# Products with C taken two tiles at a time in the first scan of a gated SSM and mixture-of-experts kernel

### What is the reference?

```python
def step(state, xs):
    d_t, B_t, C_t, u_t = xs
    dA = jnp.exp(d_t[..., None] * A)
    state = state * dA + (d_t * u_t)[..., None] * B_t[:, None, :]
    y_t = jnp.einsum('ben,bn->be', state, C_t)
    return (state, y_t)
...
y = y + D[None, :, None] * u
y = y * jax.nn.silu(z)
...
x = x + jnp.tanh(g_xattn[0]) * _L0_xattn_ref(...)
x = x + jnp.tanh(g_ffn[0]) * _L0_ffn_ref(_layernorm(x, axis=-1), ...)
```

### What does the change do?

In batch 0 VectorE multiplies two neighbouring ring slots by C in one operation of 2 x 512 columns, C being read twice by a broadcast. The pair T - 2, T - 1 comes after the scan of T for even T, and the last pair after the loop. The pair is signalled as two products at once. ScalarE's, GpSimd's and TensorE's programs are as they were.

```diff
@@ -1548,6 +1548,17 @@
                 dve.wait_ge(dve_scan, 64 * nb + T + 1)
                 dve.wait_ge(act_c, NS * nb + T // 4 + 1)
                 tt_(w, w, c_bank(nb)[:], ALU.mult).then_inc(dve_p, 1)
+
+            def c_mult_pair(T):
+                w = ring_0[:, T % NRING_0:T % NRING_0 + 2]
+                dve.wait_ge(dve_scan, T + 2)
+                dve.wait_ge(act_c, T // 4 + 1)
+                tt_(w, w, c_bank(0)[:].unsqueeze(1).broadcast_to([P, 2, L]), ALU.mult).then_inc(dve_p, 2)
+
+            def steps_0(T):
+                scan(0, T)
+                if T >= 2 and T % 2 == 0:
+                    c_mult_pair(T - 2)
 
             def steps(nb, Ts):
                 for T in Ts:
@@ -1902,12 +1913,12 @@
             gq_split(0)
             softplus_0(1)
             for T in range(64):
-                steps(0, (T,))
+                steps_0(T)
                 if T % 10 == 1:
                     gq_split(T // 10 + 1)
                 if T in (10, 14, 18, 22):
                     gate_z(0, (T - 10) // 4)
-            c_mult(0, 63)
+            c_mult_pair(62)
             gated(0)
             add_ssm(0)
             variances(1)
```

### Where does the old version spend its time?

One profiled execution on the slowest core, in us unless ns is written; L12 is line 12 of the kernel. 1 busy time (PEld: TensorE's weight loads), 2 busy tenths in 40 slices (PEclk: granted clock), 3 DMA queues, 4 the chain that ended last, 5 costly groups with the idle time before them and its releaser, 6 DMA issues.

```text
span 1653.3 us, 19443 instructions
## 1 busy us (share of the span) xinstructions
PE 1540.5 (93%) x6728; PEld 1134.7 (69%) x6728; DVE 1167.1 (71%) x1635; ACT 657.1 (40%) x1035; POOL 733.0 (44%) x536
## 2 busy tenths in 40 slices
PE   4778699798888999999999999999999999999999
PEld 3434387566666677767777777777777777777776
DVE  7899864798999867587988755788898653333333
ACT  5655343544454434443444344434543321111111
POOL 3489410598888801077778301377787000000000
PEclk8899899999989999999999999999999999999999
DMA  7698537698887674765667445577765456456652
GB/s 267 225 332 313 204 129 245 201 303 295 270 285 275 244 258 173 249 213 207 212 230 246 186 166 187 183 281 230 264 220 177 172 197 215 164 205 209 218 189 80
DMA packets 118929, 368.59 MB, mean 223 GB/s; under 512 B 21072, under 2 KB 48720, under 8 KB 103600
## 3 DMA queue, kind: packets, MB, share of 16 engines
q1 hardware_dynamic: 109360, 333.54, 57.9%
q10 hardware_dynamic: 9472, 33.82, 6.1%
HBM read 297.78 MB, written 68.16 MB: 221 GB/s over the span
## 4 chain that ended last, share of the span: by engine, by line
PE 60%; DVE 18%; ACT 6%; issue 6%; POOL 4%; DMA 4%; SPq 1%; ACTq 0%; DVEq 0%; POOLq 0%
PE b_g L773 14%; PE b_u L773 13%; PE b_u L865 8%; DVE ring L1544 4%; PE b_q L865 4%; PE b_g L865 4%; PE b_q L819 3%; PE b_g L837 3%; DVE ring L1550 3%; POOL ring L1443 2%; PE b_g L804 2%; DVE tt L1518 2%; DMA qat<-scr_qa 2%; PE b_g L797 1%; DVE z L1518 1%
## 5 line engine op out<-in xcount | busy, mean ns | idle before, releaser
L1443 POOL TENSOR_TENSOR ring<-du,rep 128x512 f32<-128x512 f32 x256 | 344.9, 1356 | 128.4 <-DVE du L1622 88.6
L773 PE MATMUL b_g<-xnb,gm 128*128 128x512 f32 (+1 forms) x1440 | 357.0, 396 | 0.9 <-DVE xnb L1521 0.9
L773 PE MATMUL b_u<-xnb,gm 128*128 128x512 f32 (+1 forms) x1440 | 349.7, 392 | 0.6 <-DVE xx L1518 0.6
L1452 POOL TENSOR_TENSOR yx<-yx,ring 128x512 f32<-128x512 f32 x192 | 262.3, 1366 | 128.5 <-DVE ring L1550 127.8
L1544 DVE TENSOR_TENSOR_SCAN ring<-b_a,ring 128x512 f32<-128x512 f32 x256 | 310.5, 1213 | 7.4 <-ACT b_a L1012 5.8
L773 PEld LDWEIGHTS b_g<-xnb,gm 128*128 128x128 f32 (+1 forms) x1440 | 251.7, 179 | 91.1 <-issue 26.7
L773 PEld LDWEIGHTS b_u<-xnb,gm 128*128 128x128 f32 (+1 forms) x1440 | 257.0, 179 | 73.1 <-DVE xx L1518 1.7
L1012 ACT ACTIVATE b_a<-delta,a_neg 128x512 f32<-128x512 f32 x256 | 173.3, 680 | 100.2 <-DVE ring L1544 100.2
L1518 DVE SCALAR_TENSOR_TENSOR tt<-tt,b_g 128x512 f32<-128x512 f32 (+1 forms) x120 | 82.0, 683 | 185.7 <-ACT tt L1012 185.4
L865 PE MATMUL b_u<-dwt,hhl 128*128 128x512 f32 (+1 forms) x720 | 191.6, 395 | 0.6 <-issue 0.5
L1012 ACT ACTIVATE tt<-b_g 128x512 f32<-128x512 f32 (+1 forms) x120 | 71.2, 593 | 267.1 <-PE b_u L804 236.2
(11 more groups left out here) (249 smaller groups left out, 2087.6 us busy)
## 6 DMA issues: line engine op xcount, KB each, us to landing
gm<-scr_gm SPq DMA_DIRECT2D x64, 1024.0 KB, 9.3
dwt<-scr_dw SPq DMA_DIRECT2D x32, 1536.0 KB, 6.4
rep<-bc_d ACTq DMA_DIRECT2D x64, 512.0 KB, 6.3
gm<-scr_gm SPq DMA_DIRECT2D x32, 768.0 KB, 4.5
scr_gm<-gm SPq DMA_DIRECT2D x20, 1024.0 KB, 7.8
dqt<-scr_dq SPq DMA_DIRECT2D x25, 640.0 KB, 8.4
qat<-scr_qa SPq DMA_DIRECT2D x25, 512.0 KB, 9.9
raw<-in_gu SPq DMA_DIRECT2D x16, 704.0 KB, 8.0
```

Of the source, the lines that this page charges most:

```text
L773: i = mm(out_b[0:IW[m], :], w, v, start=(n == 0), stop=(n == 11 and not is_routed(s)))
L1443: v.tensor_tensor(ring_at(nb, T), du[:, T % 4, :], rep[:, N % NREP, 0], ALU.mult).then_inc(pool_dbu, 1)
L1452: v.tensor_tensor(yd, yd, ring[:, T % NRING], ALU.add).then_inc(pool_y, 1)
```

### How long did it take before?

| what | value |
| --- | --- |
| median of 3 runs | 1655.06 us (1654.1 to 1660.03) |
| profiled execution, its time | 1655.15 us |
| its span | 1653.3 us |
| mean granted TensorE clock | 0.977 |
| PE busy | 1540.5 us (93%) |
| DVE (VectorE) busy | 1167.1 us (71%) |
| ACT (ScalarE) busy | 657.1 us (40%) |
| POOL (GpSimd) busy | 733.0 us (44%) |

### What was predicted before the run?

VectorE was taken to set the pace of the first scan, so a microsecond there is one at the end. Terms 3.6 + 1.7 + 1 + 0.6 - 0.5 - 1.5 gave about +5 us, from 1655 to 1660 us, range 1653.5 to 1666.

### Faster or slower?

Change in run time: +0.72%.

The changed kernel takes 1669.08 us (median of 6 runs, 1665.92 to 1673.03) against 1656.9 us for the kernel before (6 runs, 1654.1 to 1660.03). The ratio is 1.0072 with a 95% interval of 1.0058 to 1.0086: 12.2 us, slower by over 0.5%. The profiled execution took 1668.64 us, its span 1666.8 us.

The account below looks back on a forecast made before the run.

Parts of the forecast that it names:

- VectorE saves 0.5 us, 2 us at most: First scan's products: a pair holds VectorE about 1.145 us against 1.16 us for two singles, 0.5 us saved in all.
- The second of two neighbouring scans (tiles 4n+2) waits for the exponential behind the copy: First scan: without a product between, 0.24 us at 15 places, 3.6 us; weight casts at five add 1.7 us.
- TensorE gets its tiles in twos: 1 us: First scan: tiles reach TensorE later by up to a scan, delaying mask products ScalarE rounds for the splits, 1 us lost.
- Waits fall where GpSimd is the limit anyway: -1.5 us: First scan: part of the new waits falls where GpSimd is the limit anyway, taking about 1.5 us off the loss.
- The end of the scan: +0.6 us: Scan's end: both products and accumulations come together, where one accumulation ran under the last product, 0.6 us lost.

### Why was the prediction wrong?

**What caused the loss.** With single products VectorE took one scan and one product in turn; with pairs it takes two scans side by side and then one product of two tiles. The cause is this order, not the pair operation. With the same order and two operations of 512 columns in place of each wide one the kernel took 1667.9 us, against 1669.1 us with pairs and 1657 us before. In the trace, VectorE waits for ScalarE or GpSimd 14.9 us before scans and 4.5 us before splits (its operation on each rounded product with an expert's mask), against 5.3 and 1.8 us, and the stretch of the scan is 9.65 us longer. Two delays make this, both through ScalarE's fixed order. First, two scans stand side by side, and the exponential of the second is made only after the copy of C, which waits for the products: with the copy moved behind that exponential, the kernel with pairs took 1662.6 us. Second, TensorE is handed two tiles at once and reaches the transposes of an expert's mask late, while ScalarE waits for them: with the mask work moved ahead it took 1661.6 us, and the kernel before, with TensorE alone made to take its tiles in twos, went from 1657.1 to 1661.3 us. With both rearrangements the scan stretch is 122.6 us with pairs and 122.8 us with single products, and the time 1651.7 and 1648.6 us.

The prediction was 1660 us, +5, in a range of 1653.5 to 1666 us, with 0.16 for slower by over 0.5%. The side was right, and so was the first of the two delays; the second was taken for a small one and sought at the wrong place. Its terms:

- *VectorE saves 0.5 us, 2 us at most.* A product of 512 columns holds VectorE for 0.58 us from start to start, a pair for 1.11 us (67.15 to 68.26): 32 x 0.05 = 1.6 us. The saving in duration, 3.8 us, is mostly the overlap with the neighbours, which there now is once instead of twice. The Trainium skill, "VectorE: DVE Perf Modes", section on the TRN2 errata, has 120 cycles plus one for each column at 0.96 GHz for a PSUM source, by which an estimate is 658 ns and 1192 ns; the trace agrees, with 658 and 1196 ns. Its page "Vector Engine (DVE) Microarchitecture Reference", section 5.2, puts the fixed cost after overlap at some 75 ns an instruction; here it is 0.58 + 0.58 - 1.11 = 0.05 us, and the measurement decides.
- *The second of two neighbouring scans (tiles 4n+2) waits for the exponential behind the copy, 0.24 us at 15 places and 0.34 us more at five of them: 3.6 + 1.7 us.* Right in kind and near in the sum, 4.4 us more, but not place by place: 0.20 us at four places without other ScalarE work, 0.57 or 0.58 us at five with such work behind the copy, 0.47 and 0.27 us at two that had waited before, and nothing at four. At three of these four a split stands between the two scans and fills the time. It left out that such a split waits in the scan's place, as no product stands before it any more: its wait grew by 0.58 us at tiles 21, 41 and 61 and by 0.92 us at tile 1, together the 2.7 us by which the splits wait longer. The Trainium skill, "Perfetto Trace Analysis", section on the per-instruction lifecycle, calls ScalarE and VectorE strict FIFO; by that rule a waiting copy holds an exponential behind it whose own inputs are ready, and the trace agrees with its 0.20 us.
- *TensorE gets its tiles in twos: 1 us.* **This is the step that failed.** The trace has 4.2 us before the scans of tiles 5, 15, 25 and 35 and 1.0 us more for GpSimd's slot at tile 40, and with that delay alone on the kernel before the time rose by 4.1 us. I had looked at the mask products before the splits, and not at the transposes two tiles earlier, for which ScalarE waits in the middle of its exponentials: 17.7 us against 7.0 us. The sum also had no term for TensorE's clock. Before tile 35 it was 0.53 for 3.6 us, so that two tiles' accumulations took 3.5 us (135.76 to 139.28) and not the 1.8 us that they took at full clock elsewhere in the same kernel. Of the 4.2 us, 3.3 us stand at the three scans behind such a low clock and 0.9 us at tile 5; at tiles 45 and 55, with the clock full, there was at most 0.02 us. That the low clock was needed for these waits rests on such comparisons, as no run changes it alone.
- *Waits fall where GpSimd is the limit anyway: -1.5 us.* Nothing of it was found. VectorE had one wait for GpSimd, and it was new: the 1.0 us at tile 40.
- *The end of the scan: +0.6 us.* Last scan to first gating went from 2.31 to 2.44 us, and from there to the first residual sum from 4.67 to 4.55 us: nothing.

What closes the sum of the stretch: 4.4 + 4.2 + 1.0 + 2.7 us of waits, less 1.6 us for the pairs and 2.1 us because the four gates of z (one operation of VectorE each) were shorter (3.5 for 5.6 us), make 8.6 us. That is luck and no gain of the pairs: how long a gate takes goes by what GpSimd is at when it starts, as told at the end. Twelve more waits each also break one overlap of 0.08 us, an estimate of 1.0 us, which gives 9.6 us against 9.65 us measured.

**Not settled.** The medians differ by 12.2 us and the stretch by 9.65 us. In the profiled executions the first scan starts 1.0 us later, though nothing before it was changed (it starts between 61.1 and 63.1 us in all the kernels run), and the part after the stretch is 2.9 us longer. That part does not follow the pairs: 1467.8 us in the changed kernel, but 1462.4 us in the one with its order and single products, 1464.9 us before. Between pairs and singles with both rearrangements 3 us are left in the medians (1651.7 and 1648.6 us) at equal stretches; the intervals of their ratios to the kernel before just overlap (0.9957 to 0.9978 and 0.9924 to 0.9964). Of the 8.2 us that the rearrangements gave without pairs, 4.5 us are in the stretch. Why the clock is low at some masks and full at others is open too.

### What carries over to other kernels?

Joining two operations saves only what a start costs beyond the overlap, here 0.05 us a pair; ask first what the changed order does to the engines that wait for the results. Look on each neighbouring engine for work behind a wait for the joined result, such as an exponential behind a copy or a mask behind an accumulation: it comes later by the whole joined operation, and moving it ahead in its own engine's order was worth 17 us here (14 us of them in the stretch of the scan), and 8 us (4.5 us in the stretch) without the pairs. Read the clock beside such a wait: the same work took 1.8 or 3.5 us here.

### What did the runs show of the hardware?

- TensorE's granted clock fell in the middle of a stretch in which it was busy 79% of the time (108.86 of 138.00 us): 0.53 over 3.6 us, right behind 2.0 us of idleness, and back at 1.00 after it. The idle time just before does not decide it: after 3.0 us without work (before 114.84 us) the clock was 0.59, after 3.75 us (before 158.12 us) it was 1.00. Nor does work in twos by itself: with tiles in twos and single products the stretch had 0.97, as in the kernel before. The Trainium skill, "TensorE: Matmul & The Clock Gate", Part 1, says that the slow state is the default and activity lifts it; the trace agrees in part: the low clocks at the masks of tiles 15, 25 and 35 stand behind 2.0 to 3.0 us of idleness, but the 3.75 us were followed by none.
- A scan that follows a scan starts 1.13 us after it, just as a product that follows a scan: neighbours overlap by 0.08 us, whether they are of one kind or not.
- The gate of z, one operation of 128x512, took between 0.67 us and 1.80 us in the kernels here, with the same operands and no wait shown. It goes by GpSimd. Of the 32 gates in the eight kernels, 25 ended 0.54 or 0.55 us after the end of the GpSimd operation that was running when they started. The other seven, with no such operation or one that had 0.05 us left, took 0.67 to 0.69 us. One of the 25, in the changed kernel (GpSimd's operation ends at 115.06, the gate at 115.61):

```profile
113.79 1.27 POOL L1443 TENSOR_TENSOR ring<-du,rep 128x512 f32<-128x512 f32 x1
114.70 0.91 DVE L1518 SCALAR_TENSOR_TENSOR z<-dawf,z 128x512 f32<-128x512 f32 x1
```

So the 2.1 us between the gates of the two kernels come from where GpSimd's operations lay.
